# A graph network's second choice: panels' low halves by a minus-identity matmul, layer norm statistics on ScalarE, flag joins two tiles ahead

### What is the reference?

```python
def _adj_from_feats(Xa, W1, W2, W3):
    logits = (Xa @ W1) @ W2 @ (Xa @ W3).T
    order = jnp.argsort(-logits, axis=1)
    vals = jnp.take_along_axis(logits, order, axis=1)
    csum = jnp.cumsum(jax.nn.softmax(vals, axis=1), axis=1)
    keep = arange(n)[None, :] < (jnp.sum(csum < 0.9, axis=1) + 1)[:, None]
    ...  # softmax over the kept entries, others 0

def _L0_gnn_ref(X, S, ...):            # X: 1354 x 512, S = adj: 1354 x 1354
    R = (S + eye) / rowsum(S + eye)
    Xf, Xa, Z = X, X, 0
    for s in range(2):
        A = _adj_from_feats(Xa, W1, W2, W3)
        Xf, Xa = R @ Xf, A @ Xa
        Z = Z + (Xf @ U1s[s] + Xa @ U2s[s])
    return layernorm(X + Z) * gamma + beta

def _L1_gnn_ref(x, C, A):              # called with C = A = adj
    B = (A + A.T) * 0.5 + eye
    dinv = rowsum(B) ** -0.5
    return (C @ (dinv[:, None] * B * dinv[None, :])) @ x

h = relu(layernorm(x)); x = x + _L0_gnn_ref(h, adj, ...)
h = relu(layernorm(x)); x = x + _L1_gnn_ref(h, adj, adj)
```

### Which lines change?

- The panels of the second choice: ScalarE copies the high half, TensorE adds minus the high half to BIG with an identity of -1 (`minus_high`), and ScalarE copies what is left as the low half. The product takes its 22 matmuls with the high half first and waits for the low half only before the last 11.
- A panel is now turned after the product of the tile before, not ahead of it. `AHEAD` is gone: two tiles are chosen before the first weighing, and joins are queued two tiles ahead.
- Statistics: VectorE's read of the product also sums its rows (`y_sum`), ScalarE sums x1 and takes the squares about the mean (`x1_sum`, `roots`), GpSimd forms means and variances (`mean_pair`). The bn_stats of this stage are gone.
- The last layer's inverse roots of the degrees move from the end of the second choice to step one.
- The last layer's 2 I is added by a small VectorE operation on the diagonal block, not by two matmuls.
- `rg2_step` of the last tiles is placed among the choices, and the product before uses the other of the two ACC banks.

```diff
...
     nc.gpsimd.tensor_tensor(nat(XA, 1, i), AR[0:rows(i), o:o + D], nat(XA, 0, i).bitcast(F32),
                             ALU.subtract).then_inc(w_low, 1)
+def mean_pair(t):
+    pool.wait_ge(product_read, 2 * NT + min(t, NT))
+    if t >= 2:
+        pool.wait_ge(x1_summed, t - 1)
+    nc.gpsimd.tensor_scalar(means, sums, -1.0 / D, None, ALU.mult).then_inc(means_made, 1)
+    pool.wait_ge(squared, t)
+    nc.gpsimd.tensor_scalar(variances, squares, 1.0 / D, LN_EPS, ALU.mult, ALU.add)
 def scales(t):
...
     if 0 <= i < NT:
         R = rows(i)
         link(nc.gpsimd.tensor_tensor(scale_pair[0:R, 1:2], scale_pair[0:R, 1:2], dinv[0:R, i:i + 1], ALU.mult))
-    link(nc.gpsimd.tensor_tensor(shift_pair, means, scale_pair, ALU.mult))
...
+    nc.gpsimd.tensor_tensor(shift_pair, means, scale_pair, ALU.mult).then_inc(scales_made, 1)
+for t in range(1, NT + 2):
+    mean_pair(t)
+    scales(t)
+    if t - 1 < NT:
+        x1_tile(t - 1)
+    if 0 <= t - 2 < NT:
+        w_low_part(t - 2)
...
         panel_high_part(NT + i + 1)
     if i >= 1:
         t_high_part(2 * NT + i - 1)
+    if i == 2:
+        act.wait_ge(dinv_root_in, 1)
+        nc.scalar.activation(colsum, rowsum, ACT.Sqrt).then_inc(dinv_root, 1)
     act.wait_ge(weights_made, i + 1)
     product_out(NT + i, rD)
     if i >= 1:
...
     nc.scalar.copy(act_scratch, act_scratch).then_inc(act_evaluated, 1)
-act.wait_ge(dinv_root_in, 1)
-nc.scalar.activation(colsum, rowsum, ACT.Sqrt).then_inc(dinv_root, 1)
+dumps = [0]
+def dump(i):
+    dumps[0] += 1
+    if dumps[0] > 2:
+        act.wait_ge(dumped, dumps[0] - 2)
+    o = 4 * D + dumps[0] % 2 * (D // 2)
+    return AR[0:rows(i), o:o + D // 2].bitcast(BF16)
+def x1_sum(t):
+    i = t - 2
+    act.wait_ge(x1_made, i + 1)
+    if t >= 3:
+        act.wait_ge(means_made, t - 1)
+    nc.scalar.activation(dump(i), stg(2 + i % 2, i), ACT.Copy,
+                         accum_out=sums[0:rows(i), 1:2]).then_inc(dumped, 1)
+    act.wait_ge(dumped, dumps[0])
+    nc.scalar.copy(act_scratch, act_scratch).then_inc(x1_summed, 1)
 def roots(t):
-    act.wait_ge(var_made, t)
-    nc.scalar.activation(root_pair, variances, ACT.Sqrt).then_inc(root_made, 1)
+    act.wait_ge(means_made, t)
+    for i, src, c in ((t - 1, stg((t - 1) % 2, t - 1), 0), (t - 2, stg(2 + t % 2, t - 2), 1)):
+        if 0 <= i < NT:
+            R = rows(i)
+            nc.scalar.activation(dump(i), src, ACT.Square, bias=means[0:R, c:c + 1],
+                                 accum_out=squares[0:R, c:c + 1]).then_inc(dumped, 1)
+    act.wait_ge(dumped, dumps[0])
+    nc.scalar.activation(root_pair, squares, ACT.Sqrt, bias=eps_column, scale=1.0 / D).then_inc(root_made, 1)
+    nc.scalar.copy(act_scratch, act_scratch).then_inc(squared, 1)
 def y_norm(i):
     act.wait_ge(scales_made, i + 1)
...
     act.wait_ge(product_made, p - 1)
     nc.scalar.copy(pan(p % 2, 0), col2(i)).then_inc(panel_high, 1)
-panel_high_part(2 * NT)
...
+def panel_low_part(p):
+    act.wait_ge(panel_less, p - 2 * NT + 1)
+    nc.scalar.copy(pan(p % 2, 1), BIG[p % 2][:, 0:NW]).then_inc(panel_low, 1)
+for j in range(NT + 3):
+    if 0 <= j - 2 < NT:
+        y_norm(j - 2)
+    if 0 <= j - 3 < NT:
+        w_parts(j - 3)
+    if j < NT:
+        panel_high_part(2 * NT + j)
+        panel_low_part(2 * NT + j)
+    if 0 <= j - 2 < NT:
+        x1_sum(j)
+    if 1 <= j <= NT + 1:
+        roots(j)
+    if NT <= j < NT + 2:
+        sum_high_part(2 * NT + j)
 def y1_part(i):
...
 rg1_step(NT + 1)
 link(nc.vector.tensor_tensor(rowsum, colsum, rowsum, ALU.add))
 link(nc.vector.tensor_scalar(rowsum, rowsum, 0.5, 1.0, ALU.mult, ALU.add))
+link(nc.vector.tensor_scalar(positive, rowsum, 0.0, None, ALU.is_gt))
+link(nc.vector.tensor_scalar(rowsum, rowsum, 1e-30, None, ALU.max))
+nc.vector.tensor_copy(nmax, rowsum).then_inc(dinv_root_in, 1)
 for i in range(NT):
...
         weigh(0, i + 2)
     if i >= 2:
         qk_low_part(i - 2)
+    if i == 5:
+        dve.wait_ge(dinv_root, 1)
+        inverse_root(dinv, rowsum, colsum, nmax)
+        link(nc.vector.tensor_tensor(dinv, dinv, positive, ALU.mult))
     if i + 3 < NT:
         choose(0, i + 3)
     if i >= 1:
...
 search(1, between1)
-left = [i for i in range(NT) if rg2_after[i] >= evals]
...
+early = len([i for i in range(NT) if rg2_after[i] < evals])
+for i in range(early, 6):
+    rg2_step(i)
+choose(1, 0)
+rg2_step(6)
+rg2_step(7)
+choose(1, 1)
+rg2_step(8)
 link(nc.vector.tensor_scalar(half_dinv, dinv, 0.5, None, ALU.mult))
-def statistics(t):
...
+def y_sum(i):
+    R = rows(i)
+    dve.wait_ge(product_made, 2 * NT + i + 1)
+    dve.wait_ge(part_loaded[i % 2], 16 * (total(i % 2) + uses(i)))
+    dve.wait_ge(taken, i + 1)
+    nc.vector.scalar_tensor_tensor(out=stg(i % 2, i), in0=ACC[i % 2][0:R, :], scalar=rD[0:R, i:i + 1],
+                                   in1=stg(i % 2, i), op0=ALU.mult, op1=ALU.add,
+                                   accum_out=sums[0:R, 0:1]).then_inc(product_read, 1)
 def reciprocals(t):
...
     b = BIG[p % 2][:, 0:NW].rearrange("p (k c) -> p k c", c=P)
     R = rows(i)
     nc.vector.tensor_tensor(c[:, 0:NT - 1, 0:R], b[:, 0:NT - 1, 0:R], c[:, 0:NT - 1, 0:R], ALU.add)
-    nc.vector.tensor_tensor(c[0:LAST, NT - 1, 0:R], b[0:LAST, NT - 1, 0:R], c[0:LAST, NT - 1, 0:R],
-                            ALU.add).then_inc(both_summed, 1)
+    link(nc.vector.tensor_tensor(c[0:LAST, NT - 1, 0:R], b[0:LAST, NT - 1, 0:R], c[0:LAST, NT - 1, 0:R],
+                                 ALU.add))
+    nc.vector.scalar_tensor_tensor(out=c[0:R, i, 0:R], in0=ident[0:R, 0:R], scalar=2.0, in1=c[0:R, i, 0:R],
+                                   op0=ALU.mult, op1=ALU.add).then_inc(both_summed, 1)
+def both_low(i):
+    p = 3 * NT + i
     dve.wait_ge(panel_high, p + 1)
     nc.vector.tensor_tensor(pan(p % 2, 1), col2(i), pan(p % 2, 0).bitcast(F32),
                             ALU.subtract).then_inc(panel_low, 1)
-panel_low_part(2 * NT)
...
+for j in range(NT + 2):
+    if j < NT:
+        weigh(1, j)
+    if j == 0:
+        rg2_step(9)
+    if 1 <= j <= NT:
+        y_sum(j - 1)
+    if j + 2 < NT:
+        choose(1, j + 2)
+    if j == 0:
+        rg2_step(10)
+    if j >= NT:
+        both_add(j - NT)
+    if j >= 1:
+        reciprocals(j)
+    if j >= NT:
+        both_low(j - NT)
 def y1_low_part(i):
...
     pe.wait_ge(flags_made, m + 1)
     if m < NT:
         pe.wait_ge(panel_low, NT + m - 1)
-    elif m - NT > AHEAD:
-        pe.wait_ge(panel_low, 2 * NT + (m - NT) - AHEAD)
-    else:
+    elif m - NT < 2:
         pe.wait_ge(part_made, NT)
         pe.wait_ge(v_low, NT)
     nc.tensor.matmul(flag_sum(m), flag[:, 0:1], flag[:, 0:1], start=True, stop=True).then_inc(flags_joined, 1)
...
         pe.wait_ge(part_made, NT)
         pe.wait_ge(v_low, NT)
-    if p > 2 * NT:
-        pe.wait_ge(taken, min(p - 2 * NT + AHEAD, NT))
     turn_panel(p, Et(i))
 panel_of_adj(0)
...
     pe.wait_ge(panel_loaded[i % 2], 16 * uses(i))
     if i >= 2:
         pe.wait_ge(part2_made, i - 1)
-    graph_product(i, i % 2, XA, ACC[i % 2], also=ident_r).then_inc(rg_made, 1)
-    if i == NT - 4:
+    graph_product(i, i % 2, XA, ACC[(i + 1) % 2], also=ident_r).then_inc(rg_made, 1)
+    if i == 7:
         join_flags(NT)
-    if i == NT - 2:
+    if i == 9:
         join_flags(NT + 1)
-join_flags(NT + 2)
 def panel_of_adj2(i):
     pe.wait_ge(row2_loaded[i % 2], 48 * uses(i))
     if i < 2:
         pe.wait_ge(panel_low, 3 * NT - 1 + i)
         pe.wait_ge(panel_high, 3 * NT - 1 + i)
-        pe.wait_ge(taken, NT)
     else:
         pe.wait_ge(both_summed, i - 1)
     turn_panel(3 * NT + i, row2(i))
-panel_of_weights(2 * NT)
-join_flags(NT + 3)
+def minus_high(p):
+    pe.wait_ge(panel_high, p + 1)
+    for a in range(0, NW, 512):
+        b = min(a + 512, NW)
+        last = nc.tensor.matmul(BIG[p % 2][:, a:b], minus_r[:, :], pan(p % 2, 0)[:, a:b],
+                                start=False, stop=True, skip_group_check=True)
+    last.then_inc(panel_less, 1)
 for i in range(NT):
     p = 2 * NT + i
-    if i + 1 < NT:
-        panel_of_weights(p + 1)
-    else:
+    panel_of_weights(p)
+    minus_high(p)
+    if i == NT - 1:
         panel_of_adj2(0)
-    pe.wait_ge(panel_high, p + 1)
-    pe.wait_ge(panel_low, p + 1)
     if i < 2:
-        pe.wait_ge(part2_made, NT)
+        pe.wait_ge(part2_made, 10 + i)
     else:
         pe.wait_ge(product_read, p - 1)
-    graph_product(i, p % 2, XB, ACC[i % 2]).then_inc(product_made, 1)
-    if i + 2 + AHEAD < NT:
-        join_flags(NT + i + 2 + AHEAD)
+    R = rows(i)
+    n = 3 * NT
+    m = 0
+    for k in range(NT):
+        c = rows(k)
+        for rh in range(2):
+            nc.tensor.matmul(ACC[i % 2][0:R, :], pan(p % 2, 0)[0:c, k * P:k * P + R], nat(XB, rh, k),
+                             start=(m == 0), stop=False)
+            m += 1
+    pe.wait_ge(panel_low, p + 1)
+    for k in range(NT):
+        c = rows(k)
```

(64 more changed lines are left out.)

2 lines of the change are left out of this document (removed).

### What does the profiler show before the change?

The page is one execution under the profiler, slowest core; times in us unless marked ns, Lnnn a source line. Parts: engine busy times, 40 slices in busy tenths (PEclk is TensorE's granted clock), DMA queues, the critical chain, the costliest instruction groups (busy, mean ns, idle before and its releaser), DMA issues.

```text
span 1056.5 us, 10689 instructions
## 1 busy us (share of the span) xinstructions
PE 858.8 (81%) x3912; PEld 690.0 (65%) x3912; DVE 682.9 (65%) x1248; ACT 306.8 (29%) x441; POOL 102.8 (10%) x144
## 2 busy tenths in 40 slices
PE   3767999999489999859959887475466958999997
PEld 2646888776378887647738665354455747887885
DVE  6467888988777872365689985889987353442010
ACT  5553322231112221255567800111112323321000
POOL 2300000000000000000000000014344660000000
PEclk9986999999789999679989998688678979999999
DMA  8805544532011111274555452101111516434774
GB/s 289 279 4 202 202 185 179 219 148 93 24 69 41 41 42 60 83 246 138 182 200 204 162 213 96 51 1 50 31 32 60 174 52 196 149 94 142 265 252 153
DMA packets 63786, 140.08 MB, mean 133 GB/s; under 512 B 6496, under 2 KB 31300, under 8 KB 59492
## 3 DMA queue, kind: packets, MB, share of 16 engines
q1 hardware_dynamic: 63716, 139.26, 38.1%
HBM read 92.43 MB, written 46.80 MB: 132 GB/s over the span
## 4 chain that ended last, share of the span: by engine, by line
PE 47%; DVE 33%; ACT 7%; issue 5%; DMA 4%; POOL 2%; SPq 1%; DVEq 1%; ACTq 0%; POOLq 0%
PE ACC L1563 27%; DVE X L1129 5%; PE BIG L1681 5%; DVE cand L1203 4%; DVE X L1211 4%; PE ACC L1475 3%; PE ACC L1581 3%; PE BIG L1532 2%; PE BIG L1544 2%; DVE E L1268 2%; DVE PAN L1062 2%; DVE X L1224 2%; DMA E<-in_adj_dram 2%; DVE state L1047 2%; PE BIG L1493 2%
## 5 line engine op out<-in xcount | busy, mean ns | idle before, releaser
L1563 PE MATMUL ACC<-XA,PAN 128*128 128x512 f32 (+3 forms) x1452 | 353.6, 402 | 0.0
L1563 PEld LDWEIGHTS ACC<-XA,PAN 128*128 128x128 f32 (+3 forms) x1452 | 276.7, 191 | 68.1
L1563 PE MATMUL ACC<-XB,PAN 128*128 128x512 f32 (+3 forms) x726 | 178.3, 407 | 1.7 <-DVE STG L1366 1.7
L1129 DVE SCALAR_TENSOR_TENSOR X<-E,state 128x1354 bf16<-128x1354 f32 (+1 forms) x104 | 163.9, 1624 | 0.2
L1563 PEld LDWEIGHTS ACC<-XB,PAN 128*128 128x128 f32 (+3 forms) x726 | 140.3, 195 | 35.7 <-issue 1.9
L853 ACT ACTIVATE X<-E,state 128x1354 bf16<-128x1354 f32 (+1 forms) x56 | 79.1, 1414 | 14.5 <-DVE state L1183 14.5
L637 POOL TENSOR_TENSOR pairs<-pairs 128x2 f32<-128x2 f32 x12 | 2.3, 194 | 723.9 <-DVE pairs L1390 723.9
L1681 PE MATMUL BIG<-PAN,TR 128*128 128x512 f32 (+1 forms) x264 | 65.1, 409 | 4.1 <-ACT E L743 3.3
L1521 PE MATMUL BIG<-flag 128*1 128x1 f32 x44 | 4.1, 163 | 76.9 <-DVE PAN L1062 67.8
L1544 PE MATMUL BIG<-ident_r,E 128*128 128x128 f32 (+3 forms) x363 | 56.6, 316 | 11.9 <-DVE E L1268 7.9
L1062 DVE TENSOR_TENSOR PAN<-BIG,PAN 128x1408 fp32r<-128x1408 f32 x33 | 53.4, 1620 | 15.1 <-ACT PAN L782 14.7
(11 more groups left out here) (174 smaller groups left out, 996.3 us busy)
## 6 DMA issues: line engine op xcount, KB each, us to landing
PAN<-panels_d SPq DMA_DIRECT2D x22, 1408.0 KB, 6.2
panels_d<-PAN SPq DMA_DIRECT2D x11, 1408.0 KB, 5.4
AR<-in_adj_dram SPq DMA_DIRECT2D x10, 677.0 KB, 6.2
E<-in_adj_dram SPq DMA_DIRECT2D x10, 677.0 KB
E<-in_adj_dram SPq DMA_DIRECT2D x10, 640.0 KB
ht_d<-XB SPq DMA_DIRECT2D x22, 256.0 KB, 3.6
XB<-ht_d SPq DMA_DIRECT2D x11, 512.0 KB, 4.5
xat_d<-TR SPq DMA_DIRECT2D x11, 512.0 KB, 2.6
```

The costliest lines, as they stand in the source:

```text
L1129: nc.vector.scalar_tensor_tensor(out=scratch(len(evaluated))[0:R, :], in0=Et(i), scalar=t_try[0:R, i:i + 1], in1=Et(i), op0=ALU.is_gt, op1 ...
L1563: last = nc.tensor.matmul(acc[0:R, :], pan(slot, ph)[0:c, k * P:k * P + R], nat(rhs, rh, k), start=(m == 0), stop=(m == n - 1))
```

### How long did it take before?

| what | value |
|---|---|
| median of 3 runs | 1059.67 us |
| profiled execution | 1058.28 us, span 1056.5 us |
| PE busy | 858.8 us (81%) |
| DVE busy | 682.9 us (65%) |
| ACT busy | 306.8 us (29%) |
| POOL busy | 102.8 us (10%) |
| mean granted TensorE clock | 0.898 of full |
| low half of a panel (L1062, DVE) | 33 times, mean 1.62 us |
| high half of a panel (L782, ACT) | 33 times, mean 1.33 us |
| bn_stats of one tile (L1359 and L1369, DVE) | 0.68 and 0.69 us each from 720 to 760 us |

### What did the forecast say?

The prediction took VectorE to set the pace of the second choice. Its terms, -44 + 3 - 6 + 2 = -45 us, with 6 us allowed for unseen waits, gave 1020 us, 8 in 10 between 1004 and 1042.

### Did it help?

New time over old: 0.966, so faster.

The changed kernel takes 1023.74 us (median of 4 runs, 1020.49 to 1026.58), the kernel before 1059.51 us: a ratio of 0.966, 95% interval 0.9635 to 0.9686. That is 35.8 us less.

A forecast was written before the change was run, and what follows sets the result against it.

The forecast's parts named there:

- Pace of the stage: Second step's second choice: VectorE sets the pace, its period per tile falling from 19.74 to 16.0 us, about 14 without GpSimd work.
- Turning, subtraction and product: TensorE's serial chain per panel in the second choice, with ScalarE's high copy: 13.5 us, still under VectorE's 16.
- Start and end of the stage: Second choice: product 0 ends near 662, tile 9 weighed at 786, last read at 813 instead of 857.69: 44 us less.
- two terms: Start of second choice: previous product 9 ends 6 us before 645.69; after product 10's 8.4, product 0 ends near 662.
- the way from the last read into the last layer: Last read to the last layer's third product, 27 us before; adjacency sums later in VectorE's order add 2 to 3 us.
- The identity matmuls of the last layer's first product: Last layer: two identity matmuls fewer per tile, about 0.5 us each of 11, 6 us less.
- The roots in step one: Moving the last layer's inverse roots to step one costs 1 to 2 us.
- The sum without allowance: Whole kernel: -44 + 3 - 6 + 2 = -45 us.
- The 6 us allowed for unseen waits: Whole kernel: 6 us added to the sum of -45 us for waits not seen, giving 1020 us.
- The rival: Second choice: TensorE's gaps keep its clock low, product 15 us, serial chain 21, about 1100 us in all; slower 0.05.

### Why the prediction came out near, and which steps missed

The prediction was 1020 us (1004 to 1042), the measured time 1023.74 us. The main cause of the gain is what it named: VectorE, which sets the pace of the second choice, has less to do per tile. With its low halves and its bn_stats put back in the new order the kernel took 1046.34 us (1041.79 to 1056.46), so they are worth roughly 22.6 of the 35.8 us in all and 29.2 us within the stage, where the time between VectorE's reads of two successive products fell from 20.1 to 16.2 us. In the changed kernel VectorE does not wait at all at eight of its eleven reads, so it does set the pace there. The rest goes with the new order. How much the lighter work would bring in the old order was not run, so the split holds only for this way of taking the change apart.

- Pace of the stage. Forecast was 16.0 us per tile where VectorE is loaded, and about 14 for tiles that GpSimd does not disturb; the trace shows 16.22 in the later tiles, and 13.5 and 14.8 us in the first two periods. Turning, subtraction and product were forecast as one chain of 13.5 us that stays under that; it took 13.9 us. With only the low halves put back on VectorE the kernel took 1043.16 us, with only bn_stats put back 1038.53 us. That the low halves cost more than their 1.62 us each lies in a wait: the last 11 matmuls of a product then start only behind the subtraction, and VectorE idles 1.6 to 2.5 us at each read from the second to the ninth.
- Start and end of the stage. Product 0 was forecast to end near 662 us, tile 9 to be weighed at 786, the last read at 813; the trace has the first read at 662.1, tile 9 weighed at 786.1 and the last read at 814.0. That these times fit is in part luck, as two terms missed and cancelled: product 9 of the stage before ended 3.1 us earlier than in the kernel before, not 6, and from the end of product 10 to the first read it took 11.1 us, not 14. And the forecast did not name what makes the early start cheap: VectorE's last reads of the product before now stand among the choices. Put back ahead of the first weighing, with everything else as changed, they cost 9.1 us (1032.84 us), because VectorE then idles 9.05 and 7.67 us at them.
- That there are fewer tiles left after the last choice (29.5 us instead of 55.8) looks in the trace like most of the gain. It is not by itself a gain: the kernel before with one tile chosen ahead instead of three took 1061.12 us. The part after its last choice was 20.4 us shorter and its choices 21.9 us longer, since two more tiles are read before the last choice and VectorE waits for the stage before. The new order gains where those waits are filled: with all of VectorE's work put back, the stage still took 17.7 us less than before.
- The step that missed most: for the way from the last read into the last layer 2 to 3 us more were allowed. It took 9.7 us more, 29.2 instead of 19.5. The forecast had seen that the last layer's first two sums of adj and its transpose now stand behind the last read in VectorE's order, but not that TensorE has nothing else to do meanwhile (7.80 us idle) and that the high halves of both sums wait on ScalarE behind the longer chain of statistics, the first until 819.84 us and the second until 830.70 us. With both sums moved ahead the way took 22.1 us; the kernel took 1019.23 us, 4.5 us less, though single executions of the two kernels overlap. The chain itself is the smaller part, 3.4 us by the kernel with bn_stats put back.
- The identity matmuls of the last layer's first product were put at 6 us; its eleven tiles took 3.7 us less (90.4 to 86.7 us). The kernel that keeps them and only chooses fewer tiles ahead took 88.5 us for the same stretch, so they are worth 1.9 or 3.7 us, by the profile that is compared. The duration of such a pair in a timeline overlaps with the matmul behind it: in the kernel before one pair runs from 622.00 to 622.73 us and the next matmul starts at 622.57.
- The roots in step one were put at 1 to 2 us. The stage starts 3.2 us later in the profile, but that can't be read as their price: six kernels with the roots in step one needed 119.1 to 125.9 us for the same stretch of it (first to last subtraction of a query tile), the kernel before 120.7 us.
- The last product took 2.9 us more (88.9 to 91.8 us), which the forecast put at nothing. In the chain that ended last DMA rises from 4% to 9% of the span. From 965 us on that chain is one unbroken row of matmuls in the kernel before; from 925 us on in the kernel after it goes through six stores of output tiles, 6.4 to 8.1 us each, and two loads of panels, 7.5 and 7.3 us:

```profile
by line: DMA out_dram<-STG 42.1%; PE ACC L1592 29.0%; DMA PAN<-panels_d 15.3%; SPq L506 3.1%; SPq L578 2.0%; DVE STG L1467 1.4%; issue 1.0%; SPq L505 0.1%
```

  The kernel before with one tile chosen ahead, whose last product is unchanged, took 92.7 us for the same piece, so the difference may be chance; it was not tried.
- The sum without allowance was -45 us; the two profiles differ by 34.8. Up to the last read the kernel gained 43.7 us where 42 were forecast (44 less the 2 for the roots), the way into the last layer cost 6.7 us more than forecast, the identity matmuls brought 2.3 less, and the last product 2.9: 10.2 us of misses. The 6 us allowed for unseen waits covered most of that without naming any of it, which is luck.
- The rival, that TensorE falls to its lower clock and its serial chain becomes the limit (1100 us), did not come: the granted clock was 0.80 to 0.83 of full from 680 to 800 us, against 0.76 to 0.87 before, and TensorE's chain of 13.9 us still fitted under 16.2.

The windows of the kernel before and then of the kernel after show that last point (window, length in us, then busy us and instructions of PE, PEld, DVE, ACT and POOL, the granted clock, DMA share, GB/s):

```profile
680.00:720.00 40.00, 29.69 (x124) 23.80 (x122) 35.94 (x69) 4.34 (x5) 6.69 (x9) 0.87 0.11 33
720.00:760.00 40.00, 21.38 (x92) 17.67 (x92) 36.02 (x68) 7.16 (x10) 17.89 (x22) 0.77 0.13 40
```

```profile
680.00:720.00 40.00, 32.81 (x130) 25.96 (x130) 36.69 (x72) 18.87 (x38) 19.08 (x27) 0.83 0.16 53
720.00:760.00 40.00, 28.28 (x116) 21.87 (x116) 35.95 (x66) 18.19 (x32) 23.77 (x33) 0.81 0.15 47
```

VectorE is busy for 36 to 37 of 40 us in both kernels, TensorE for 21 to 30 before and 28 to 33 after.

### What carries over to other kernels?

Where one engine sets the pace of a stage, count what each tile costs it and move that to engines with slack, even at the price of more instructions: here three more matmuls and about 4 us of ScalarE per tile (45.3 us of busy time over 11 tiles) cost 3.4 us of a longer chain at the end, and a period shorter by 3.9 us was worth 20 to 30 us. A shorter queue of prepared tiles alone brought nothing here: it pays where the pacing engine has something to do in the gap that it opens; put its waits for the stage before behind work that it can already do. Count the waits too: a piece of work that stands between two engines costs the pacing engine more than its own length, as the low halves did. After such a change look at the border to the next stage: what used to be ready in time there now stands behind the last tile.

### What did the runs show of the hardware?

In these traces small VectorE operations with two SBUF inputs take several times as long while GpSimd works. In the kernel after, the same 8-element operation in the two rounds of one choice:

```profile
696.52 1.29 POOL L630 TENSOR_TENSOR XA<-AR,XA 128x512 fp32r<-128x512 f32 x1
...
696.63 1.20 DVE L1251 SCALAR_TENSOR_TENSOR take<-cum,state,cand 128x8 f32<-128x8 f32 x1
...
701.56 0.23 DVE L1251 SCALAR_TENSOR_TENSOR take<-cum,state,cand 128x8 f32<-128x8 f32 x1
```

1.20 us beside a GpSimd operation of 1.29 us, 0.23 us without one; it also goes the other way, a GpSimd operation on pairs takes 1.44 us beside VectorE's 1.55 us subtraction of weights and 0.19 us alone. The Trainium skill, GPSIMD Engine Reference, section Specifications, says that GpSimd's SBUF interfaces are shared with VectorE and contend with VectorE instructions that have two SBUF inputs; the trace agrees.

In the choices of the kernel after, 19 of 55 such operations (L1249, L1251 and L1273) take 1.01 to 1.20 us, each begun while a GpSimd operation ran; the others take 0.16 to 0.24 us. That is about 17 us of the 170.5 us of the choices, on the engine that sets the pace; in the kernel before, where fewer products are read before the last choice, operations are stretched by about 10 us in all. What keeping the two engines apart would bring was not tried. It also shows in the period: between the reads at 675.63 and 690.43 us VectorE is busy for 14.4 us, between those at 706.66 and 722.88 us for 15.8 with the same instructions, and L1249 and L1251 take 1.8 us more in the second, the first operation of a choice 0.3 us less.

TensorE's granted clock can differ where two kernels run the same code. In step one, whose code is the same in both, the windows of the kernel after and then of the kernel with VectorE's work put back:

```profile
364.00:372.00 8.00, 7.65 (x43) 7.53 (x44) 5.27 (x11) 1.80 (x4) 0.00 (x0) 0.64 0.12 45
```

```profile
363.00:371.00 8.00, 7.39 (x53) 6.73 (x54) 6.14 (x11) 2.35 (x5) 0.00 (x0) 1.00 0.15 59
```

The granted clock is 0.64 of full in one and 1.00 in the other, after waits of 1.26 and 1.29 us for the same flag. From the first to the last subtraction of a query tile step one took 125.9 us in the first and 120.1 in the second; this window can account for about 3 us of that (an estimate, 8 us times 0.36). What makes the clock fall in one and not in the other stays open. Differences of 3 to 6 us between single executions of such kernels should be read from a stage, not from the total.
